# Bias terms of three graph convolutions moved into PSUM, with PSUM rings of three in place of four

## The chip, the cores and the metric

The kernel runs on one core of one Trainium2 chip. The metric is device time in microseconds (us), as the median of several runs. One more execution was taken with the hardware profiler; all rows below are from it.

The core has five engines with a queue each: TensorE (PE in the rows; its weight loads are PEld), VectorE (DVE), ScalarE (ACT), GpSimd (POOL) and SyncE (SP). An engine works through its queue in order and meets the others by semaphores. SBUF is the working memory; PSUM, in eight banks, is where TensorE writes.

## What is computed

A graph network on 50,000 nodes with 128 features and 25,000 edges sorted by destination. A relational block of two layers comes first, and then a block of three graph convolutions, which alone the change touches:

```python
def _graph_conv(h, edge_fea, src, dst, inv_sqrt_deg, W, b, residual, act):
    m = h[src] + edge_fea
    agg = jax.ops.segment_sum(m, dst, num_segments=h.shape[0])
    rst = agg @ W + b
    rst = rst * inv_sqrt_deg
    if residual:
        rst = rst + h
    if act:
        rst = jax.nn.relu(rst)
    return rst

h = _graph_conv(node_fea, edge_fea, src, dst, inv_sqrt_deg, W0, b0, True, True)
h = _graph_conv(h, edge_fea, src, dst, inv_sqrt_deg, W1, b1, True, True)
h = _graph_conv(h, edge_fea, src, dst, inv_sqrt_deg, W2, b2, False, False)
```

All tensors are float32. The bias enters as `b * inv_sqrt_deg`, one scaled copy per node, and for nodes without incoming edges as `b` alone.

## The kernel before

The program first computes node rows, slot tables and the two relational layers; after those come `conv(3)`, `conv(4)` and `conv(5)`, one after the other, each a block of its own with a barrier behind it. The edges are cut into 196 tiles of 128 (`TILES`), the tiles into 28 groups of seven (`U`). Every engine's queue is written out by hand: a loop over steps t, in which an engine works on tile t minus a fixed skew. The skews are T = 3 (transposes), SCAN = 4, W = 6, FOLD = 7 and OUT = 8.

For tile n, in the order in which data flows:

- GpSimd gathers 128 source rows into `state` by an indirect DMA (L1034 in convolution 3, L1038 in 4 and 5), at most 14 tiles ahead of the transposes (`t_done`). In convolution 5 it also scatters the result rows of tile n - 8 (L1044) behind the gather of tile n.
- TensorE transposes the gathered rows and the edge features and adds them in PSUM, `t_ps[n % PS]` (L1155, L1157).
- VectorE runs a segmented sum along the edges, the scan (L1102), from `t_ps` into `agg_t[n % PS]`. Its other inputs are the 8-bit `joins` and one column of the tile before.
- TensorE multiplies the sums with the weights into `p_ps[n % PS]` (L1164), as two passes.
- VectorE scales that, adds the residual with the bias in it and writes `out_h` (L1120).

So `t_ps`, `agg_t` and `p_ps` are rings of `PS` = 4 slots, and the eight PSUM banks are taken by the four `t_ps` and the four `p_ps`. Three waits guard the slots: a transpose waits for the scan PS tiles back, a scan for the weight matmul PS tiles back, a weight matmul for the output PS tiles back.

Once per group: ScalarE writes seven scaled copies of the bias into `shift` (L1135), VectorE adds them to the loaded residual rows `res` (L1110, the fold, 896 columns). In convolutions 3 and 4 VectorE also adds the bias to the nodes' own rows in `state` (L1127) and ScalarE applies the relu to both (L1140, L1143). SyncE loads edge features and residual rows a group at a time and stores the outputs.

Of the kernel before, what the change touches and what calls it, by code (L numbers as in the profile page):

```python
# [19 lines left out]
ACT = mybir.ActivationFunctionType  # L20
F32 = mybir.dt.float32
# [3 lines left out]
P = 128  # L25
# [5 lines left out]
U = 7  # L31
RING = 2 * U
# [5 lines left out]
NP = DGROUPS * DG * P  # L38
PAD_NODE = N
GROUPS = TILES // U  # L40
PS = 4
PUT = 8
HALF = TILES // 2
SKIP = float(1 << 20)
# [30 lines left out]
def wait_for(eng, sem, value):  # L75

    if isinstance(value, int) and value <= 0:
        return
    eng.wait_ge(sem, value)  # L79
# [13 lines left out]
class Program:  # L93
# [868 lines left out]
    def conv(self, layer):  # L962


        nc, last_layer = self.nc, layer == 5
        with ExitStack() as ctx:
            def sb(name, shape, dt=F32):
                return ctx.enter_context(nc.sbuf_tensor(f"c{layer}_{name}", shape, dt))
# [3 lines left out]
            def sem(name):  # L972
                sems.append(nc.alloc_semaphore(f"c{layer}_{name}"))
                return sems[-1]
# [1 line left out]
            state = self.state  # L976
            edge = sb("edge", [P, RING, P])
            res = sb("res", [P, RING, P])
            shift = sb("shift", [P, RING, P])
            agg_t = sb("agg_t", [P, PS, P])  # L980
            out_h = sb("out_h", [P, RING, P])
            t_ps = [ctx.enter_context(nc.psum_tensor(f"c{layer}_t_ps{i}", [P, 512], F32)) for i in range(PS)]
            p_ps = [ctx.enter_context(nc.psum_tensor(f"c{layer}_p_ps{i}", [P, 512], F32)) for i in range(PS)]

            is_slot = sb("is_slot", [P, TILES]) if layer == 3 else None
            slot_f = sb("slot_f", [P, TILES]) if layer == 3 else None
# [4 lines left out]
            res_loaded = [sem(f"res_loaded{i}") for i in range(2)]  # L991
            out_stored = [sem(f"out_stored{i}") for i in range(2)]
            joins_loaded = [sem(f"joins_loaded{i}") for i in range(2)]
            t_done, agg_set, p_done, out_set, out_relu, local_set, local_relu, shift_set, res_set = (
                sem("t_done"), sem("agg_set"), sem("p_done"), sem("out"),
                sem("out_relu"), sem("local"), sem("local_relu"), sem("shift"), sem("res_set"))
            ctx.callback(self.free, sems)
            block = ctx.enter_context(nc.Block())

# [3 lines left out]
            residual = {3: self.h2_table[NP:NP + EP, :], 4: self.h3_table, 5: self.x2_slots}[layer]  # L1003
            w, bias = self.gw[layer - 3], self.gb[layer - 3]

            T, SCAN, W, OUT = 3, 4, 6, 8
            FOLD = OUT - 1
            DRAIN = OUT + U + 2

            def at(t, skew):  # L1010

                return t - skew if 0 <= t - skew < TILES else None

            def half_at(t, skew):

                n = at(t, skew)
                return n // U if n is not None and n % U == 0 else None

            def half(t, g):
                return t[:, g % 2 * U:(g % 2 + 1) * U, :].rearrange("p k c -> p (k c)")  # L1020
# [8 lines left out]
            @block.gpsimd  # L1029
            def _(pool):  # L1030
                def gather(n):
                    wait_for(pool, t_done, n - RING + 1)
                    if layer == 3:
                        pool.indirect_dma_start(state[:, n, :], None, source[:, :],  # L1034
                                                bass.IndirectOffsetOnAxis(ap=idx[:, n:n + 1], axis=0)).then_inc(gathered[n % RING], 16)
                    else:

                        pool.indirect_dma_start(state[:, n, :], None, source[:, :],  # L1038
                                                bass.IndirectOffsetOnAxis(ap=idx[:, n:n + 1], axis=0),
                                                bounds_check=EP - 1, oob_is_err=False).then_inc(gathered[n % RING], 16)  # L1040

                def scatter(n):
                    wait_for(pool, out_set, n + 1)
                    pool.indirect_dma_start(self.out[:, :], bass.IndirectOffsetOnAxis(ap=self.end_idx[:, n:n + 1], axis=0),  # L1044
                                            out_h[:, n % RING, :], None, bounds_check=NP - 1,
                                            oob_is_err=False).then_inc(scattered[n % RING], 16)

                for n in range(TILES + PUT):
                    if n < TILES:
                        gather(n)  # L1050
                    if last_layer and n >= PUT:
                        scatter(n - PUT)
                if last_layer:
                    for r in range(RING):
                        pool.wait_ge(scattered[r], 16 * TURNS)  # L1055
# [27 lines left out]
            @block.vector  # L1083
            def _(v):
                if layer == 3:
                    nc.vector.tensor_scalar(is_slot[:, :], self.state_idx[:, :], float(NP), None, ALU.is_ge)
                    nc.vector.tensor_scalar(slot_f[:, :], self.state_idx[:, :], SKIP - float(NP), None, ALU.add).then_inc(pick, 1)
                    v.wait_ge(pick, 1)
                    nc.vector.scalar_tensor_tensor(out=self.slot_idx[:, :], in0=is_slot[:, :], scalar=-SKIP, in1=slot_f[:, :],
                                                   op0=ALU.mult, op1=ALU.add).then_inc(pick, 1)  # L1090
                for t in range(TILES + DRAIN):
                    n = at(t, SCAN)
                    if n is not None:
                        s, prev = n % PS, (n - 1) % PS

                        end = P - 1 if (n - 1) % 2 == 0 else 0
                        v.wait_ge(t_done, n + 1)
                        if layer == 3:
                            v.wait_ge(joins_loaded[n // U % 2], 16 * (n // RING) + 16)
                        wait_for(v, p_done, n - PS + 1)  # L1100
                        wait_for(v, agg_set, n)
                        nc.vector.tensor_tensor_scan(along(agg_t[:, s, :], n), along(self.joins[:, n * P:(n + 1) * P], n),  # L1102
                                                     along(t_ps[s][:, 0:P], n), agg_t[:, prev, end:end + 1] if n else 0.0,
                                                     ALU.mult, ALU.add).then_inc(agg_set, 1)
                    g = half_at(t, FOLD)
                    if g is not None:

                        v.wait_ge(res_loaded[g % 2], 16 * (g // 2) + 16)
                        v.wait_ge(shift_set, U * g + U)
                        nc.vector.tensor_tensor(half(res, g), half(res, g), half(shift, g), ALU.add).then_inc(res_set, 1)  # L1110
                    n = at(t, OUT)
                    if n is not None:
                        s, r = n % PS, n % RING
                        v.wait_ge(p_done, n + 1)
                        v.wait_ge(res_set, n // U + 1)
                        if last_layer:
                            wait_for(v, scattered[r], 16 * (n // RING))
                        else:
                            wait_for(v, out_stored[r // U], 16 * (n // RING))
                        nc.vector.scalar_tensor_tensor(out=out_h[:, r, :], in0=p_ps[s][:, 0:P], scalar=self.isd_col[:, n:n + 1],  # L1120
                                                       in1=res[:, r, :], op0=ALU.mult, op1=ALU.add).then_inc(out_set, 1)
                    g = half_at(t, OUT + U)
                    if g is not None and not last_layer:

                        v.wait_ge(t_done, U * g + U)
                        own = state[:, U * g:U * g + U, :]
                        nc.vector.tensor_tensor(own, own, bias[:, None, :].broadcast_to([P, U, P]), ALU.add).then_inc(local_set, 1)  # L1127

            @block.scalar
            def _(act):  # L1130
                for t in range(TILES + DRAIN):
                    n = at(t, 0)
                    if n is not None:
                        wait_for(act, res_set, n // U - 1)
                        nc.scalar.activation(shift[:, n % RING, :], bias[:, :], ACT.Copy,  # L1135
                                             scale=self.isd_col[:, n:n + 1]).then_inc(shift_set, 1)
                    g = half_at(t, OUT + U)
                    if g is not None and not last_layer:
                        act.wait_ge(out_set, U * g + U)
                        nc.scalar.activation(half(out_h, g), half(out_h, g), ACT.Relu).then_inc(out_relu, 1)  # L1140
                        act.wait_ge(local_set, g + 1)
                        own = state[:, U * g:U * g + U, :].rearrange("p k c -> p (k c)")
                        nc.scalar.activation(own, own, ACT.Relu).then_inc(local_relu, 1)  # L1143
# [77 lines left out]
```

## Time and profile before

| | us |
|---|---|
| median of 3 runs | 2693.74 (2693.3 to 2697.85) |
| profiled execution, its own time | 2693.82 |
| span of its instructions | 2692.1 |
| GpSimd busy in the span | 2008.7 (75%) |
| TensorE busy (matmuls) | 1858.4 (69%) |
| VectorE busy | 1714.3 (64%) |
| ScalarE busy | 1190.5 (44%) |

The span runs from the first to the last instruction. Busy shares are means over stages with different limits; the three convolutions take the last 1110 us of the span. GpSimd's time is that of writing out the DMAs that it issues, not that of moving their data. "PEclk" in a row is the granted clock of TensorE as a share of its full 2.4 GHz, so 0.50 is 1.2 GHz.

### The profile page before, as it was taken

The numbers are of one execution on the slowest core, as the hardware profiler recorded it, in microseconds if no ns is written. First come the engines' busy times: TensorE is split into PE (matmuls) and PEld (weight loads), VectorE is DVE, ScalarE is ACT, GpSimd is POOL, SyncE is SP. The second block draws the span as 40 slices with busy tenths as digits, with TensorE's granted clock in tenths as the row PEclk, the third lists the DMA queues.
The fourth block names the chain that finished last, engine by engine and source line by source line (L and its number), as shares of the span: only waits on it lengthen the run. The fifth ranks groups of instructions, "written<-read, shape, count | busy, mean of one in ns | idle before, by whom it ended". The sixth has DMA issues, their size and how long they took to land. (4 is left out here: it accounts for less than half of the span.)

```text
span 2692.1 us, 47834 instructions
## 1 busy us (share of the span) xinstructions
PE 1858.4 (69%) x9807; PEld 1552.6 (58%) x9807; DVE 1714.3 (64%) x6274; ACT 1190.5 (44%) x3555; POOL 2008.7 (75%) x1974
## 2 busy tenths in 40 slices
PE   5777888378888887999999965665556544344443
PEld 4666677357777775788888855554555433232332
DVE  6777999456666665888888866666666633333332
ACT  5787999411111112787777743443343411110100
POOL 7777777667777775777777757776777677777777
PEclk9999999789999998999999976766666755555555
DMA  9999888343444443444444446665455432222221
GB/s 205 228 257 235 306 291 303 141 131 122 134 134 128 134 134 100 138 150 148 160 153 139 159 138 199 204 206 169 147 159 149 148 96 71 83 72 81 76 77 49
DMA packets 268514, 414.00 MB, mean 154 GB/s; under 512 B 53504, under 2 KB 141342, under 8 KB 268372
## 3 DMA queue, kind: packets, MB, share of 16 engines
q1 hardware_dynamic: 200226, 324.80, 39.0%
q0 software_dynamic: 62784, 85.13, 12.2%
q10 hardware_dynamic: 5362, 2.57, 0.5%
q14 instruction: 101, 0.83, 0.1%
q8 instruction: 41, 0.67, 0.1%
HBM read 250.01 MB, written 180.46 MB: 160 GB/s over the span
## 5 line engine op out<-in xcount | busy, mean ns | idle before, releaser
L937 PE MATMUL r_y_ps<-w,r_ht_masked 128*128 128x256 f32 x3136 | 750.4, 383 | 0.0
L1155 PE MATMUL c_t_ps<-ident,state 128*128 128x128 f32 x588 | 251.3, 427 | 550.2 <-DMA state<-h_table,slot_idx 433.3
L1102 DVE TENSOR_TENSOR_SCAN c_agg_t<-joins,c_agg_t,c_t_ps 128x128 f32<-128x128 uint8 x585 | 278.4, 476 | 525.2 <-PE c_t_ps L1157 520.5
L937 PEld LDWEIGHTS r_y_ps<-w,r_ht_masked 128*128 128x128 f32 x3136 | 572.0, 193 | 62.9 <-issue 0.2
L1038 POOL DMA_INDIRECT state<-h_table,slot_idx x392 | 421.6, 1075 | 138.8 <-issue 92.7
L1155 PEld LDWEIGHTS c_t_ps<-ident,state 128*128 128x128 f32 x588 | 113.7, 193 | 637.6 <-DMA state<-h_table,slot_idx 509.6
L1135 ACT ACTIVATE c_shift<-gb,isd_col 128x128 f32<-128x128 f32 x588 | 180.0, 387 | 447.2 <-DVE c_res L1110 438.2
L1164 PE MATMUL c_p_ps<-gw,c_agg_t 128*128 128x128 f32 x1176 | 346.1, 395 | 7.8 <-DVE c_out_h L1120 7.7
L881 ACT ACTIVATE r_odd<-r_y_ps,odd_col 128x128 f32<-128x128 f32 x392 | 143.9, 367 | 418.3 <-PE r_y_ps L937 414.8
L1164 PEld LDWEIGHTS c_p_ps<-gw,c_agg_t 128*128 128x128 f32 x1176 | 295.7, 309 | 14.3 <-DVE c_agg_t L1102 10.7
L777 DVE SCALAR_TENSOR_TENSOR r_msg<-r_a_ps,join_col,r_msg 128x128 f32<-128x128 f32 x390 | 136.6, 350 | 248.1 <-PE r_a_ps L930 245.9
L1034 POOL DMA_INDIRECT state<-h_table,state_idx x196 | 209.2, 1067 | 81.2 <-issue 39.6
L1044 POOL DMA_INDIRECT result<-c_out_h,end_idx x196 | 214.5, 1094 | 60.2 <-issue 52.3
L709 POOL DMA_INDIRECT r_src_h<-p_table,r_idx_now x196 | 196.3, 1001 | 74.4 <-issue 46.0
L609 POOL DMA_INDIRECT state_idx<-row_of_node,src_c x196 | 200.7, 1024 | 67.3 <-issue 57.9
L602 POOL DMA_INDIRECT row_of_node<-slot_ids,end_idx x196 | 197.3, 1007 | 62.3 <-issue 47.0
L711 POOL DMA_INDIRECT r_dst_row<-in_x,r_idx_now x196 | 194.8, 994 | 59.8 <-issue 53.4
L709 POOL DMA_INDIRECT r_src_h<-h_table,r_idx_now x196 | 185.7, 947 | 72.0 <-issue 56.1
L1157 PE MATMUL c_t_ps<-ident,c_edge 128*128 128x128 f32 x588 | 232.7, 396 | 0.0
L711 POOL DMA_INDIRECT r_dst_row<-p_table,r_idx_now x196 | 185.4, 946 | 59.8 <-issue 47.9
L1120 DVE SCALAR_TENSOR_TENSOR c_out_h<-c_p_ps,isd_col,c_res 128x128 f32<-128x128 f32 x588 | 192.4, 328 | 0.2
L946 PE MATMUL r_t_ps<-ident,r_src_h 128*128 128x128 f32 x392 | 114.3, 292 | 105.2 <-DMA r_src_h<-h_table,r_idx_now 59.2
(116 smaller groups left out, 3959.7 us busy)
## 6 DMA issues: line engine op xcount, KB each, us to landing
h_table<-h_ring SPq DMA_DIRECT2D x196, 256.0 KB
c_edge<-in_edge SPq DMA_DIRECT2D x84, 448.0 KB
x_ring<-in_x SPq DMA_DIRECT2D x98, 256.0 KB
p_table<-p_out_ring SPq DMA_DIRECT2D x98, 256.0 KB
result<-res_ring SPq DMA_DIRECT2D x98, 256.0 KB
r_pair_bc<-pairs SPq DMA_DIRECT2D x56, 448.0 KB
c_res<-h_table SPq DMA_DIRECT2D x56, 448.0 KB
h_table<-c_out_h SPq DMA_DIRECT2D x56, 448.0 KB
```

Of the source, the lines that this page charges most:

```text
L602: pool.indirect_dma_start(self.row_of_node[:, :], bass.IndirectOffsetOnAxis(ap=self.end_idx[:, n:n + 1], axis=0), slot_ids[:, n:n + 1], No ...
L609: pool.indirect_dma_start(self.state_idx[:, n:n + 1], None, self.row_of_node[:, :], bass.IndirectOffsetOnAxis(ap=src_c[:, n:n + 1], axis=0 ...
L709: pool.indirect_dma_start(src_h[:, j, :], None, src_table[:, :], bass.IndirectOffsetOnAxis(ap=idx_now[:, j, 0:1], axis=0)).then_inc(src_go ...
L711: pool.indirect_dma_start(dst_row[:, j, :], None, dst_table[:, :], bass.IndirectOffsetOnAxis(ap=idx_now[:, j, 1:2], axis=0)).then_inc(dst_ ...
L937: last = nc.tensor.matmul(y_ps[s][:, 0:2 * P], ht_masked[:, (j - Y) % 7, q, :], w[:, 2 * q:2 * q + 2, :].rearrange("c r o -> c (r o)"), st ...
L1034: pool.indirect_dma_start(state[:, n, :], None, source[:, :], bass.IndirectOffsetOnAxis(ap=idx[:, n:n + 1], axis=0)).then_inc(gathered[n % ...
L1038: pool.indirect_dma_start(state[:, n, :], None, source[:, :], bass.IndirectOffsetOnAxis(ap=idx[:, n:n + 1], axis=0), bounds_check=EP - 1, ...
L1044: pool.indirect_dma_start(self.out[:, :], bass.IndirectOffsetOnAxis(ap=self.end_idx[:, n:n + 1], axis=0), out_h[:, n % RING, :], None, bou ...
L1102: nc.vector.tensor_tensor_scan(along(agg_t[:, s, :], n), along(self.joins[:, n * P:(n + 1) * P], n), along(t_ps[s][:, 0:P], n), agg_t[:, p ...
L1155: nc.tensor.matmul(t_ps[s][:, 0:P], state[:, n, :], self.ident[:, :], start=True, stop=False, is_transpose=True)
L1157: nc.tensor.matmul(t_ps[s][:, 0:P], edge[:, r, :], self.ident[:, :], start=False, stop=True, is_transpose=True).then_inc(t_done, 1)
L1164: nc.tensor.matmul(p_ps[s][:, 0:P], agg_t[:, s, :], w[:, :], start=True, stop=True).then_inc(p_done, 1)
```

## The change

`PS` goes from 4 to 3, so six banks hold the rings. The two banks that this gives hold the bias: `shift_ps` with the scaled copies of four tiles (`PART`), and `bias_ps` with the plain one, which ScalarE copies there once per convolution. The fold is cut in two, for the first four and the last three tiles of a group, since only four copies have room; ScalarE writes the copies of a part once the part before has been folded. OUT goes from 8 to 9, and with it FOLD from 7 to 8; ScalarE's copies move from step 0 to step 4. The own rows' addition reads `bias_ps`. Nothing else in the program reads `PS`.

```diff
-PS = 4
+PS = 3
+PART = 4
...
-            shift = sb("shift", [P, RING, P])
...
+            shift_ps = ctx.enter_context(nc.psum_tensor(f"c{layer}_shift_ps", [P, PART, P], F32))
+            bias_ps = ctx.enter_context(nc.psum_tensor(f"c{layer}_bias_ps", [P, 512], F32))
...
-            T, SCAN, W, OUT = 3, 4, 6, 8
+            T, SCAN, SHIFT, W, OUT = 3, 4, 4, 6, 9
...
+            def part_of(n):
+
+                return 2 * (n // U) + (n % U >= PART)
...
-                        v.wait_ge(res_loaded[g % 2], 16 * (g // 2) + 16)
-                        v.wait_ge(shift_set, U * g + U)
-                        nc.vector.tensor_tensor(half(res, g), half(res, g), half(shift, g), ALU.add).then_inc(res_set, 1)
+                        r, size = n % RING, PART if n % U == 0 else U - PART
+                        v.wait_ge(res_loaded[n // U % 2], 16 * (n // RING) + 16)
+                        v.wait_ge(shift_set, n + size)
+                        nc.vector.tensor_tensor(res[:, r:r + size, :], res[:, r:r + size, :], shift_ps[:, 0:size, :],
+                                                ALU.add).then_inc(res_set, 1)
...
-                        nc.vector.tensor_tensor(own, own, bias[:, None, :].broadcast_to([P, U, P]), ALU.add).then_inc(local_set, 1)
+                        nc.vector.tensor_tensor(own, own, bias_ps[:, None, 0:P].broadcast_to([P, U, P]), ALU.add).then_inc(local_set, 1)
...
+                if not last_layer:
+                    nc.scalar.activation(bias_ps[:, 0:P], bias[:, :], ACT.Copy).then_inc(bias_kept, 1)
...
-                        wait_for(act, res_set, n // U - 1)
-                        nc.scalar.activation(shift[:, n % RING, :], bias[:, :], ACT.Copy,
+                        wait_for(act, res_set, part_of(n))
+                        nc.scalar.activation(shift_ps[:, n % U % PART, :], bias[:, :], ACT.Copy,
```

VectorE in convolution 3 before, some way into it. The digit behind `t_ps` or `p_ps` is the ring slot; the listing prints the scan (L1102) under the name SCALAR_TENSOR_TENSOR, as it does the output (L1120).

```order
L1102 SCALAR_TENSOR_TENSOR c3_agg_t<-joins,c3_agg_t,c3_t_ps1 128x128
L1110 TENSOR_TENSOR c3_res<-c3_res,c3_shift 128x896
L1120 SCALAR_TENSOR_TENSOR c3_out_h<-c3_p_ps1,isd_col,c3_res 128x128
L1102 SCALAR_TENSOR_TENSOR c3_agg_t<-joins,c3_agg_t,c3_t_ps2 128x128
L1120 SCALAR_TENSOR_TENSOR c3_out_h<-c3_p_ps2,isd_col,c3_res 128x128
L1127 TENSOR_TENSOR state<-state,gb0 128x896
L1102 SCALAR_TENSOR_TENSOR c3_agg_t<-joins,c3_agg_t,c3_t_ps3 128x128
L1120 SCALAR_TENSOR_TENSOR c3_out_h<-c3_p_ps3,isd_col,c3_res 128x128
```

VectorE at the same place now (the scan is L1109, the fold L1118, the output L1129, the own rows L1137):

```order
L1109 SCALAR_TENSOR_TENSOR c3_agg_t<-joins,c3_agg_t,c3_t_ps2 128x128
L1118 TENSOR_TENSOR c3_res<-c3_res,c3_shift_ps 128x512
L1129 SCALAR_TENSOR_TENSOR c3_out_h<-c3_p_ps0,isd_col,c3_res 128x128
L1109 SCALAR_TENSOR_TENSOR c3_agg_t<-joins,c3_agg_t,c3_t_ps0 128x128
L1129 SCALAR_TENSOR_TENSOR c3_out_h<-c3_p_ps1,isd_col,c3_res 128x128
L1137 TENSOR_TENSOR state<-state,c3_bias_ps 128x896
L1109 SCALAR_TENSOR_TENSOR c3_agg_t<-joins,c3_agg_t,c3_t_ps1 128x128
L1129 SCALAR_TENSOR_TENSOR c3_out_h<-c3_p_ps2,isd_col,c3_res 128x128
```

Before, an output behind a scan has the scan's slot number: it is the tile four back in a ring of four. Now it has the next number: it is the tile five back in a ring of three.

TensorE in convolution 3 before, from the same part of it:

```order
L1155 MATMUL c3_t_ps1<-ident,state 128x128
L1157 MATMUL c3_t_ps1<-ident,c3_edge 128x128
L1164 MATMUL c3_p_ps2<-gw0,c3_agg_t 128x128
L1155 MATMUL c3_t_ps2<-ident,state 128x128
L1157 MATMUL c3_t_ps2<-ident,c3_edge 128x128
L1164 MATMUL c3_p_ps3<-gw0,c3_agg_t 128x128
```

TensorE there now:

```order
L1167 MATMUL c3_t_ps0<-ident,state 128x128
L1169 MATMUL c3_t_ps0<-ident,c3_edge 128x128
L1176 MATMUL c3_p_ps0<-gw0,c3_agg_t 128x128
L1167 MATMUL c3_t_ps1<-ident,state 128x128
L1169 MATMUL c3_t_ps1<-ident,c3_edge 128x128
L1176 MATMUL c3_p_ps1<-gw0,c3_agg_t 128x128
```

The order of TensorE's work stays: the transposes of tile n, then the weight matmul of tile n - 3. Only the slots move: the two now have the same number.

## Rows read from the trace of the kernel before

**Rows 1.** Busy time by stretch, one per convolution; the columns are in its head line.

```profile
core 0: us, PE busy (x) PEld busy (x) DVE busy (x) ACT busy (x) POOL busy (x), PEclk, DMA share, GB/s
1581.90:1860.80 278.90, 164.96 (x784) 143.96 (x784) 185.91 (x449) 110.71 (x254) 209.21 (x196) 0.68 0.66 197
1860.80:2151.30 290.50, 166.70 (x784) 149.63 (x784) 187.37 (x448) 110.72 (x254) 221.36 (x197) 0.68 0.50 151
2151.30:2692.10 540.80, 216.18 (x784) 160.22 (x784) 169.73 (x420) 59.49 (x194) 414.71 (x392) 0.50 0.27 76
```

**Rows 2.** GpSimd's groups by line: busy us, mean ns | idle before, releasers.

```profile
L1038 POOL DMA_INDIRECT state<-h_table,slot_idx x392 | 421.6, 1075 | 138.8 <-issue 92.7 <-PE c_t_ps L1157 21.3 <-POOLq L117 19.9
L1044 POOL DMA_INDIRECT result<-c_out_h,end_idx x196 | 214.5, 1094 | 60.2 <-issue 52.3 <-DVE c_out_h L1120 5.8 <-DMA result<-c_out_h,end_idx 1.2
L1034 POOL DMA_INDIRECT state<-h_table,state_idx x196 | 209.2, 1067 | 81.2 <-issue 39.6 <-POOLq L117 21.7 <-PE c_t_ps L1157 19.8
```

**Rows 3.** Single lines of GpSimd: ns min/median/max, first and last start.

```profile
L1034 POOL DMA_INDIRECT state<-h_table,state_idx x196: 943/947/1852, 1581.9 to 1848.9; - x196
L1038 POOL DMA_INDIRECT state<-h_table,slot_idx x392: 993/1022/1916, 1860.9 to 2673.1; - x196
L1044 POOL DMA_INDIRECT result<-c_out_h,end_idx x196: 972/1008/1757, 2163.3 to 2684.7; - x196
```

**Rows 4.** Timeline, convolution 3: start us, us, instruction [idle before it].

```profile
1649.05 1.07 DVE L1110 TENSOR_TENSOR c_res<-c_res,c_shift 128x896 f32<-128x896 f32 x1
...
1649.27 1.67 POOL L1034 DMA_INDIRECT state<-h_table,state_idx  x1 [0.30 <-issue]
...
1650.04 0.34 DVE L1120 SCALAR_TENSOR_TENSOR c_out_h<-c_p_ps,isd_col,c_res 128x128 f32<-128x128 f32 x1
```

**Rows 5.** Who waited for whom in convolution 3: total us, times, longest us.

```profile
PE c_t_ps L1155 <- DMA state<-h_table,state_idx: 109.3, 56, 15.9
...
PE c_p_ps L1164 <- DVE c_out_h L1120: 5.4, 11, 0.9
```

**Rows 6.** Timeline of the program's first stage, ahead of the convolutions.

```profile
130.34 0.97 POOL L602 DMA_INDIRECT row_of_node<-slot_ids,end_idx  x1 [0.30 <-issue]
...
130.50 0.68 DVE L400 TENSOR_TENSOR x_ring<-p_ps,b 128x512 f32<-128x512 f32 x1
```

**Rows 7.** VectorE's groups by line and shape.

```profile
L1110 DVE TENSOR_TENSOR c_res<-c_res,c_shift 128x896 f32<-128x896 f32 x84 | 89.7, 1067 | 0.0
...
L400 DVE TENSOR_TENSOR x_ring<-p_ps,b 128x512 f32<-128x512 f32 x98 | 66.4, 677 | 0.0
...
L1127 DVE TENSOR_TENSOR state<-state,gb 128x896 f32<-128x896 f32 x56 | 60.6, 1082 | 0.0
```

**Rows 8.** Timeline, one tile of convolution 5.

```profile
2406.15 0.42 PE L1157 MATMUL c_t_ps<-ident,c_edge 128*128 128x128 f32 x1
2406.16 0.55 PEld L1164 LDWEIGHTS c_p_ps<-gw,c_agg_t 128*128 128x128 f32 x2
2406.37 0.63 PE L1164 MATMUL c_p_ps<-gw,c_agg_t 128*128 128x128 f32 x2
2406.61 0.48 DVE L1102 TENSOR_TENSOR_SCAN c_agg_t<-joins,c_agg_t,c_t_ps 128x128 f32<-128x128 uint8 x1 [3.22 <-PE c_t_ps L1157]
...
2407.01 0.33 DVE L1120 SCALAR_TENSOR_TENSOR c_out_h<-c_p_ps,isd_col,c_res 128x128 f32<-128x128 f32 x1
```

**Rows 9.** Timeline of convolution 3 where a weight matmul waited for an output.

```profile
1614.22 0.32 DVE L1120 SCALAR_TENSOR_TENSOR c_out_h<-c_p_ps,isd_col,c_res 128x128 f32<-128x128 f32 x1
...
1614.66 0.30 PEld L1164 LDWEIGHTS c_p_ps<-gw,c_agg_t 128*128 128x128 f32 x2 [0.85 <-DVE c_agg_t L1102]
1614.69 0.46 PE L1164 MATMUL c_p_ps<-gw,c_agg_t 128*128 128x128 f32 x2 [0.64 <-DVE c_out_h L1120]
```

**Rows 10.** Busy time by stretch, two in a row within convolution 3.

```profile
1657.80:1661.20 3.40, 3.40 (x18) 3.40 (x18) 2.88 (x7) 0.31 (x1) 2.48 (x4) 0.54 0.23 61
1661.30:1664.60 3.30, 1.64 (x12) 1.17 (x11) 3.30 (x9) 2.62 (x7) 2.65 (x3) 1.00 0.79 257
```

**Rows 11.** The first transpose (ns min/median/max, first start); convolution 3's last outputs.

```profile
L1155 PE MATMUL c_t_ps<-ident,state x588: 272/421/477, 1588.8 to 2676.3; 128*128 128x128 f32 x196
...
1853.93 1.66 DVE L1120 SCALAR_TENSOR_TENSOR c_out_h<-c_p_ps,isd_col,c_res 128x128 f32<-128x128 f32 x5
```

More of the change, by code:

```diff
@@ L993, in conv @@
             joins_loaded = [sem(f"joins_loaded{i}") for i in range(2)]
-            t_done, agg_set, p_done, out_set, out_relu, local_set, local_relu, shift_set, res_set = (
+            t_done, agg_set, p_done, out_set, out_relu, local_set, local_relu, shift_set, res_set, bias_kept = (
                 sem("t_done"), sem("agg_set"), sem("p_done"), sem("out"),
-                sem("out_relu"), sem("local"), sem("local_relu"), sem("shift"), sem("res_set"))
+                sem("out_relu"), sem("local"), sem("local_relu"), sem("shift"), sem("res_set"),
+                sem("bias_kept"))
             ctx.callback(self.free, sems)
@@ L1104, in _ @@
                                                      ALU.mult, ALU.add).then_inc(agg_set, 1)
-                    g = half_at(t, FOLD)
-                    if g is not None:
-                        v.wait_ge(res_loaded[g % 2], 16 * (g // 2) + 16)
-                        v.wait_ge(shift_set, U * g + U)
-                        nc.vector.tensor_tensor(half(res, g), half(res, g), half(shift, g), ALU.add).then_inc(res_set, 1)
+                    n = at(t, FOLD)
+                    if n is not None and n % U in (0, PART):
+                        r, size = n % RING, PART if n % U == 0 else U - PART
[3 more added lines that the diff above has]
+                                                ALU.add).then_inc(res_set, 1)
                     n = at(t, OUT)
@@ L1114, in _ @@
                         v.wait_ge(p_done, n + 1)
-                        v.wait_ge(res_set, n // U + 1)
+                        v.wait_ge(res_set, part_of(n) + 1)
                         if last_layer:
@@ L1125, in _ @@
                         v.wait_ge(t_done, U * g + U)
+                        v.wait_ge(bias_kept, 1)
                         own = state[:, U * g:U * g + U, :]
-                        nc.vector.tensor_tensor(own, own, bias[:, None, :].broadcast_to([P, U, P]), ALU.add).then_inc(local_set, 1)
+                        nc.vector.tensor_tensor(own, own, bias_ps[:, None, 0:P].broadcast_to([P, U, P]), ALU.add).then_inc(local_set, 1)
             @block.scalar
             def _(act):
+                if not last_layer:
+                    nc.scalar.activation(bias_ps[:, 0:P], bias[:, :], ACT.Copy).then_inc(bias_kept, 1)
                 for t in range(TILES + DRAIN):
-                    n = at(t, 0)
+                    n = at(t, SHIFT)
                     if n is not None:
-                        wait_for(act, res_set, n // U - 1)
-                        nc.scalar.activation(shift[:, n % RING, :], bias[:, :], ACT.Copy,
+                        wait_for(act, res_set, part_of(n))
+                        nc.scalar.activation(shift_ps[:, n % U % PART, :], bias[:, :], ACT.Copy,
                                              scale=self.isd_col[:, n:n + 1]).then_inc(shift_set, 1)
```

## The prediction

> **What bounds the kernel now.** The change touches nothing outside the three convolutions, so I read first the busy time by stretch, with one stretch for each: 278.9, 290.5 and 540.8 us [rows 1]. In all three GpSimd is the busiest engine, and it issues one indirect DMA per tile in convolutions 3 and 4 (the gather) and two in convolution 5 (gather and scatter). An undisturbed one takes 0.947 us in convolution 3, 1.02 in the gathers of the other two and 1.008 us in the scatter, by the medians, and 0.30 us lie before each [rows 2 to 4]. So GpSimd can give a tile every 1.25 us in convolution 3, 1.32 us in convolution 4 and 2.63 us in convolution 5; over 196 tiles that is 245, 259 and 515 us, most of each stretch. The waits agree: TensorE's transposes in convolution 3 wait 109.3 us for gathers to land, and its matmul with the weights waits for VectorE's output only 5.4 us, in 11 waits [rows 5].
>
> Some of GpSimd's DMAs take longer. The group of convolution 3 is busy 209.2 us where 196 at the median would be 185.6, an excess of 23.6 us; that of convolutions 4 and 5 holds 421.6 us against 392 x 1.022 = 400.6, an excess of 21.0; the scatters 214.5 against 196 x 1.008 = 197.6, an excess of 16.9 [rows 2, 3]. The timeline shows where: a DMA of 1.67 us lies beside the 1.07 us addition at L1110 [rows 4], which reads two SBUF tensors, as L1127 does. An addition with one input in PSUM (L400, 0.68 us) lies inside a GpSimd DMA of 0.97 us [rows 6], which is in the range of the undisturbed ones. So the change removes a real cost: at most 23.6 + 21.0 + 16.9 = 62 us.
>
> **The change part by part.**
>
> *Operands in PSUM.* All two-SBUF additions in the convolutions go. The fold of 896 columns becomes one of 512 and one of 384. L400 has the 512 shape with one PSUM input: 0.677 us. The 384 lies between three quarters of that and all of it, 0.51 to 0.68; I take 0.55, as a fixed start is part of any. Together 1.23 us per seven tiles where L1110 takes 1.067 [rows 7]. The addition to the own rows keeps its 1.08 us, its length being the same. No row has ScalarE writing PSUM; its rows end below at the present copies and above at twice them. ScalarE is busy 110.7 of 278.9 us in convolution 3 [rows 1], so even twice as long copies stay hidden. That they now start only when the previous part has been folded leaves them three tiles' time; I cost it at nothing, and if that cover were gone the fold, and with it every output, would wait. The one extra copy per convolution for the bias runs before the first gather lands: nothing.
>
> *Rings of three, and OUT one step later.* This is the part that counts, and the diff shows it only together with the order of the queues. Write T(n), W(n) for TensorE's transposes and its matmul with the weights, S(n) for VectorE's scan, O(n) for its output. Three waits form a circle:
>
> - W(n) writes a ring slot that O must have read: O(n-4) before, O(n-3) after.
> - S(n) writes a slot of the aggregate that W must have read: W(n-4) before, W(n-3) after.
> - On VectorE's queue O(n-4) stood right behind S(n); now O(n-5) does, so O(n-3) stands behind S(n+2).
>
> Before: W(n) frees S(n+4), and O(n) behind it frees W(n+4). One lap of the circle carries four tiles. After: W(n-1) frees S(n+2), behind S(n+2) stands O(n-3), and O(n-3) frees W(n). One lap carries **one** tile: scan, output and matmul of every tile run in series, VectorE and TensorE taking turns. T(n+3) stands between W(n-1) and W(n) on TensorE and runs while VectorE works, so it adds nothing.
>
> The price of a lap comes from the timeline. At the lower level of the clock (a tile of convolution 5) [rows 8]: start of the scan to start of the output 2406.61 to 2407.01, 0.39 to 0.40; the output 0.33; the matmul from the start of its first weight load, 2406.16, to its end at 2406.37 + 0.63, 0.84; from the end of a TensorE matmul (2406.15 + 0.42) to the scan that waits for it, 0.04. From the end of an output to the weight load that waited for it: 1614.22 + 0.32 to 1614.66, 0.12 [rows 9]. Sum: 0.39 + 0.33 + 0.12 + 0.84 + 0.04 = 1.72 us. The two folds stand between scan and output, and each starts its successor about 0.08 us before its own end, as L1110 does (1649.05 to 1650.04 for 1.07) [rows 4]: (1.23 - 0.16)/7 = 0.15 us a tile. The addition to the own rows runs while the matmul does: begun as the output ends and with the same overlap behind it, it lets the next scan start 0.33 + 1.0 = 1.33 us after the output's start, no later than the 0.33 + 0.12 + 0.84 + 0.04 = 1.33 of the path through TensorE. So **1.87 us per tile** at the lower level, against 1.42 and 1.48 us now (278.9 and 290.5 over 196).
>
> At the full level the matmul takes 1614.66 to 1614.69 + 0.46, 0.49 us [rows 9]: 1.37 + 0.15, and the own addition now sticks out by 1.33 - 0.98 = 0.35 us in seven tiles, 0.05: 1.57 us per tile. That too is slower than now.
>
> *Which level.* In convolutions 3 and 4 the granted clock is 0.68 on average, in convolution 5 it is 0.50 [rows 1]. The full level (2.4 GHz) comes after a run of tiles worked off back to back: TensorE busy 3.40 of 3.40 us, then 1.00 granted in the next 3.3 us [rows 10]. In convolution 5, where every tile's matmuls stand apart, it stays at 1.2 GHz. The circle allows no back-to-back run any more, whatever lies ready. I take the lower level.
>
> The Trainium skill, TensorE: Matmul & The Clock Gate, section "A second HAM failure mode: psum-queue depth-cycling", tells of a kernel whose TensorE paused between groups as it cycled through PSUM banks, so that the clock went to and fro between its levels. By it the convolutions would run at a mix of the two, not at the lower one; that is the second rival.
>
> *The sum.* Around the steady laps lie, in convolution 3 as now, some 6.9 us from the first gather to the first transpose and 5.3 us from the last output, which ends at 1853.93 + 1.66, to the next convolution's first gather [rows 3, 11]; the first nine tiles come at GpSimd's 1.25 us, ahead of the circle, which gives 9 x 0.62 = 5.6 us back. Convolution 3: 196 x 1.87 + 6.6 = 373 us, up 94. Convolution 4, with a first transpose about 1 us sooner: 372 us, up 82. Convolution 5: GpSimd needs 2.63 us per tile, above the lap's 1.87, so it stays the bound. Behind the scatter of tile n-8 all later gathers queue; it comes right after gather n and now needs the scan of tile n-3 instead of n-4, and the gather of n-3 ended three tiles, about 7.9 us, earlier: enough for 1.87 us of lap and a landing. It gains its stalls: 17 us less. Together +94 + 82 - 17 = +159 us on the profiled execution's 2693.8 us, which is the median of the runs (2693.74): **2853 us**. GpSimd's lost stalls in convolutions 3 and 4 are worth nothing there, since it will stand waiting for transposed tiles. An error of 0.03 us in the lap is 12 us in the sum.
>
> **The rivals.**
>
> *Full clock.* Lap 1.57: the nine early tiles give back 2.9 us, so convolution 3 is 196 x 1.57 + 6.9 + 5.3 - 2.9 = 317 (+38), convolution 4 316 (+26), convolution 5 -17: 2741 us. For it: convolutions 3 and 4 reach that level often today [rows 1]. Against: no runs of tiles.
>
> *A mix of both levels.* The clock rises now and then and falls again, as in convolutions 3 and 4 today; half of the time at each level gives (2853 + 2741)/2 = 2797 us. For it speaks the 0.68 of today, against it the even spacing of a circle. This is where the section of the Trainium skill named above would lead.
>
> *The other side: rings of three are slack enough, and GpSimd stays the bound in all three.* Then the 62 us of stalls go and nothing comes: 2632 us. It decides at a lap of 1.25 to 1.32 us; below that the circle costs nothing. Against it: even the full-clock lap without the folds is 1.37. It needs the output to overlap the scan, or a matmul that is released earlier than the queue order says. The Trainium skill, Perfetto Trace Analysis, section "Matmuls", asks that independent groups rotate through PSUM banks, so that reading one out overlaps the next; three banks still rotate, and by that rule this case would hold.
>
> *The stalls stay in convolution 5,* because what delays GpSimd is the addition's write or its length, not its second input: 2853 + 17 = 2870 us. Against it L400 [rows 6].
>
> **How the numbers follow.** Lower clock 0.60; mix 0.17; full clock 0.08; stalls stay 0.06; GpSimd-bound 0.06; a sum that comes out near zero 0.03. The prediction is 2853 us. The range must leave out at most 0.2: from 2750 (the mix at three quarters full clock is 2769) to 2880 (stalls stay, with 10 us of error in the lap); left out are the full clock, the fast case and zero, 0.17. A measurement of this kernel tells about 0.2% from no change; by the cases faster 0.06, same 0.03, slower 0.91.
>
> **What would show it.** In the profile after: GpSimd's gathers at 0.95 to 1.02 us on average (else the first part is wrong), but with idle time before them that ends at TensorE's transposes; TensorE's matmul with the weights waiting for VectorE's output in nearly every tile of convolutions 3 and 4, instead of 11 times; scans there about 1.87 us apart on average; the clock at 0.50 in all three; convolution 5 some 17 us shorter. The prediction is wrong if scans still come in bursts well under 1.3 us apart, if TensorE still mostly waits for gathers, or if the clock is full.

## The result, and the profile after

| | before | after |
|---|---|---|
| median of the runs, us | 2695.8 (2693.3 to 2699.25, 4 runs) | 2891.94 (2890.57 to 2893.85, 4 runs) |
| ratio, 95% interval | | 1.0729 (1.0715 to 1.0742) |
| span of the profiled execution, us | 2692.1 | 2889.6 |
| GpSimd busy, us | 2008.7 | 1942.0 |
| VectorE busy, us | 1714.3 | 1741.8 |

The kernel became slower by 196 us where 157 to 159 were forecast, and its time lies 12 us above the range. Busy time by stretch, one stretch per convolution, answers to [rows 1]:

```profile
core 0: us, PE busy (x) PEld busy (x) DVE busy (x) ACT busy (x) POOL busy (x), PEclk, DMA share, GB/s
1585.00:1986.70 401.70, 233.66 (x784) 161.00 (x784) 199.52 (x477) 111.99 (x254) 184.82 (x197) 0.50 0.48 137
1986.70:2364.90 378.20, 232.95 (x784) 160.92 (x784) 199.53 (x476) 111.80 (x254) 195.61 (x196) 0.50 0.40 116
2364.90:2889.60 524.70, 225.83 (x784) 159.81 (x784) 171.38 (x448) 60.71 (x194) 397.33 (x392) 0.50 0.27 78
```

| stretch, us | before | forecast | after |
|---|---|---|---|
| convolution 3 | 278.9 | 373 | 401.7 |
| convolution 4 | 290.5 | 372 | 378.2 |
| convolution 5 | 540.8 | 524 | 524.7 |

The stretches add +122.8 + 87.7 - 16.1 = 194.4 us. Another 3.1 us lie ahead of them: the first gather of convolution 3 starts at 1585.0 instead of 1581.9. In the other kernels below, whose program up to there is the same, it starts between 1580.3 and 1587.9, so this is the scatter of the stages ahead. The granted clock is 0.50 in all three stretches.

GpSimd's single lines (ns min/median/max, first and last start), to [rows 3]; in the changed kernel L1041 gathers in convolution 3, L1045 in 4 and 5, and L1051 scatters:

```profile
L1041 POOL DMA_INDIRECT state<-h_table,state_idx x196: 939/942/1032, 1585.0 to 1948.8; - x196
...
L1045 POOL DMA_INDIRECT state<-h_table,slot_idx x392: 993/1000/1029, 1986.7 to 2870.0; - x196
...
L1051 POOL DMA_INDIRECT result<-c_out_h,end_idx x196: 972/1008/1022, 2377.6 to 2882.3; - x196
```

The longest is 1.03 us, where it was 1.76 to 1.92. The stalls are gone, and not because the DMAs keep clear of the additions. In the timelines of the two kernels, 130 DMAs of the three convolutions before start while one of the two-SBUF additions runs, and all 109 that took more than 1.2 us are among them. In the changed kernel 86 start while an addition with one operand in PSUM runs, and none of them takes more than 1.02 us. Here is one in convolution 4, begun 0.47 us into an own rows' addition that is as long as before:

```profile
2104.06 1.08 DVE L1137 TENSOR_TENSOR state<-state,c_bias_ps 128x896 f32<-128x896 f32 x1
...
2104.53 1.00 POOL L1045 DMA_INDIRECT state<-h_table,slot_idx  x1 [1.33 <-PE c_t_ps L1169]
```

So it is the second SBUF operand that matters, and not the length of the addition or its write into SBUF. Who waited for whom in convolution 3 (total us, times, longest), to [rows 5]; L1167 and L1169 are the transposes, L1176 the weight matmul, L1109 the scan, L1129 the output:

```profile
PEld c_p_ps L1176 <- DVE c_agg_t L1109: 225.1, 191, 1.8
DVE c_agg_t L1109 <- PE c_p_ps L1176: 180.9, 162, 1.1
POOL state L1041 <- PE c_t_ps L1169: 167.6, 161, 1.7
PE c_p_ps L1176 <- DVE c_out_h L1129: 154.2, 191, 1.5
...
PE c_t_ps L1167 <- DMA state<-h_table,state_idx: 16.8, 2, 15.5
```

The waits have turned round. The weight matmul waits for the output 191 times instead of 11, the scan waits for the weight matmul 162 times, GpSimd waits for transposed tiles, and the transposes hardly wait for gathers. One lap of convolution 3, from the timeline:

```profile
1700.33 0.48 DVE L1109 TENSOR_TENSOR_SCAN c_agg_t<-joins,c_agg_t,c_t_ps 128x128 f32<-128x128 uint8 x1 [1.12 <-PE c_p_ps L1176]
1700.73 0.32 DVE L1129 SCALAR_TENSOR_TENSOR c_out_h<-c_p_ps,isd_col,c_res 128x128 f32<-128x128 f32 x1
...
1701.17 0.50 PEld L1176 LDWEIGHTS c_p_ps<-gw,c_agg_t 128*128 128x128 f32 x2 [1.02 <-DVE c_agg_t L1109]
1701.20 0.77 PE L1176 MATMUL c_p_ps<-gw,c_agg_t 128*128 128x128 f32 x2 [0.65 <-DVE c_out_h L1129]
...
1702.17 0.48 DVE L1109 TENSOR_TENSOR_SCAN c_agg_t<-joins,c_agg_t,c_t_ps 128x128 f32<-128x128 uint8 x1 [1.12 <-PE c_p_ps L1176]
```

Scan, output and matmul follow one another with nothing beside them: 0.40 to the output, 0.32, 0.12 to the weight load, 0.80 to the end of the matmul (1701.97), and then 0.20 until the scan starts. The lap is 1702.17 - 1700.33 = 1.84 us without a fold; 1.72 was forecast. It is typical: 0.20 or 0.21 us lie between matmul and scan in all 162 places of convolution 3 where the scan is listed as waiting for the matmul. The same hop in convolution 4:

```profile
2102.53 0.50 PEld L1176 LDWEIGHTS c_p_ps<-gw,c_agg_t 128*128 128x128 f32 x2 [1.50 <-DVE c_agg_t L1109]
2102.56 0.77 PE L1176 MATMUL c_p_ps<-gw,c_agg_t 128*128 128x128 f32 x2 [1.13 <-DVE c_out_h L1129]
...
2103.42 0.48 DVE L1109 TENSOR_TENSOR_SCAN c_agg_t<-joins,c_agg_t,c_t_ps 128x128 f32<-128x128 uint8 x1 [1.01 <-issue]
```

From 2102.56 + 0.77 = 2103.33 to 2103.42 it is 0.09 us. The folds, by line and shape, take 662 + 529 ns = 1.19 us where 1.23 was taken, and ScalarE's copies keep them waiting for 0.6 us in all:

```profile
L1118 DVE TENSOR_TENSOR c_res<-c_res,c_shift_ps 128x512 f32<-128x512 f32 x84 | 55.6, 662 | 0.0
L1118 DVE TENSOR_TENSOR c_res<-c_res,c_shift_ps 128x384 f32<-128x384 f32 x84 | 44.5, 529 | 0.6 <-ACT c_shift_ps L1147 0.6
```

### The profile page after: what moved, and what is told of

It reads as the page before. It is cut to its first block and busy times, and to the rows that moved or that the text cites. A ratio compares the mean times of both kernels' runs of the same rounds, so it can differ in the third digit from the quotient of the medians.

```text
span 2889.6 us, 48064 instructions
## 1 busy us (share of the span) xinstructions
PE 2005.5 (69%) x9807; PEld 1586.9 (55%) x9807; DVE 1741.8 (60%) x6358; ACT 1194.3 (41%) x3557; POOL 1942.0 (67%) x1974
## 5 line engine op out<-in xcount | busy, mean ns | idle before, releaser
L1109 DVE TENSOR_TENSOR_SCAN c_agg_t<-joins,c_agg_t,c_t_ps 128x128 f32<-128x128 uint8 x585 | 280.4, 479 | 691.6 <-PE c_p_ps L1176 558.4
L1176 PE MATMUL c_p_ps<-gw,c_agg_t 128*128 128x128 f32 x1176 | 428.0, 468 | 299.0 <-DVE c_out_h L1129 298.4
L1045 POOL DMA_INDIRECT state<-h_table,slot_idx x392 | 395.8, 1010 | 279.0 <-PE c_t_ps L1169 130.0
L1147 ACT ACTIVATE c_shift_ps<-gb,isd_col 128x128 f32<-128x128 f32 x588 | 187.5, 357 | 912.3 <-DVE c_res L1118 909.7
L1176 PEld LDWEIGHTS c_p_ps<-gw,c_agg_t 128*128 128x128 f32 x1176 | 301.8, 317 | 453.2 <-DVE c_agg_t L1109 444.4
L1167 PE MATMUL c_t_ps<-ident,state 128*128 128x128 f32 x588 | 257.8, 438 | 309.6 <-DMA state<-h_table,slot_idx 290.9
L1167 PEld LDWEIGHTS c_t_ps<-ident,state 128*128 128x128 f32 x588 | 126.1, 214 | 366.0 <-DMA state<-h_table,slot_idx 347.4
L1041 POOL DMA_INDIRECT state<-h_table,state_idx x196 | 184.8, 943 | 202.3 <-PE c_t_ps L1169 167.6
L1169 PE MATMUL c_t_ps<-ident,c_edge 128*128 128x128 f32 x588 | 247.5, 421 | 0.0
L1051 POOL DMA_INDIRECT result<-c_out_h,end_idx x196 | 197.2, 1006 | 61.5 <-issue 57.2
L1129 DVE SCALAR_TENSOR_TENSOR c_out_h<-c_p_ps,isd_col,c_res 128x128 f32<-128x128 f32 x588 | 194.0, 331 | 1.2 <-PE c_p_ps L1176 1.1
```

What stands on the lines that cost most here:

```text
L1167: nc.tensor.matmul(t_ps[s][:, 0:P], state[:, n, :], self.ident[:, :], start=True, stop=False, is_transpose=True)
L1169: nc.tensor.matmul(t_ps[s][:, 0:P], edge[:, r, :], self.ident[:, :], start=False, stop=True, is_transpose=True).then_inc(t_done, 1)
L1176: nc.tensor.matmul(p_ps[s][:, 0:P], agg_t[:, s, :], w[:, :], start=True, stop=True).then_inc(p_done, 1)
```

## The experiments

The theory is the prediction's circle: with rings of three and OUT = 9 together a lap carries one tile. Its rivals are that three slots are too few whatever the order, that the later output costs, and that the bias terms in PSUM cost. Four kernels take the parts apart; a fifth, with rings of four and the operands in PSUM, does not fit into the eight banks. They were timed beside 13 runs of the kernel before, with a median of 2693.29 us.

**The skew alone** (before, rings of four; FOLD, which is OUT - 1 in the program, moves with OUT here and below):

```diff
-            T, SCAN, W, OUT = 3, 4, 6, 8
+            T, SCAN, W, OUT = 3, 4, 6, 9
```

> The kernel before with OUT = 9 (and FOLD = 8) alone: rings of four, bias terms in SBUF. Circle theory: the output of n-4 stands behind the scan of n+1, which needs the matmul of n-3: three tiles per lap, no change, 2696 us (2685 to 2710). Rival (the later output by itself delays stores, loads or scatters): slower by more than 0.5%.

Measured: 2695.24 us, ratio to before 1.0006 (0.999 to 1.0023). The later output costs nothing.

**Rings of three alone** (before, OUT = 8, bias terms in SBUF):

```diff
-PS = 4
+PS = 3
```

> The kernel before with PS = 3 alone: OUT stays 8, bias terms stay in SBUF. Circle theory: two tiles per lap, still under GpSimd's pace, so no change: 2696 us (2685 to 2710), with the 1.6 us DMAs of GpSimd still there. Rival 1 (three slots are too few): well above, 2790 or more.

Measured: 2676.29 us, ratio 0.9930 (0.9913 to 0.9946). Three slots are enough; the rival falls. But the theory expected no change, and the kernel is 17 us faster. By stretch:

```profile
1584.60:1868.80 284.20, 183.54 (x784) 145.71 (x784) 190.52 (x449) 110.74 (x254) 210.78 (x196) 0.61 0.65 193
1868.80:2155.20 286.40, 182.94 (x784) 150.47 (x784) 189.89 (x448) 110.66 (x254) 215.50 (x196) 0.60 0.51 153
2155.20:2677.80 522.60, 216.07 (x784) 160.78 (x784) 170.04 (x420) 59.49 (x195) 396.62 (x392) 0.50 0.28 79
```

In convolutions 3 and 4 GpSimd is still busy 211 and 216 us, so the stalls are there, as expected. But convolution 5 takes 522.6 us instead of 540.8, although its folds still add two SBUF operands. The last experiment goes after that.

**Rings of three and the skew, bias terms left in SBUF:**

```diff
-PS = 4
+PS = 3
...
-            T, SCAN, W, OUT = 3, 4, 6, 8
+            T, SCAN, W, OUT = 3, 4, 6, 9
```

> The kernel before with PS = 3 and OUT = 9, bias terms left in SBUF: the circle without the PSUM operands. Circle theory: one tile per lap, 1.84 us in convolution 3 and 1.73 in convolution 4 plus 0.99/7 = 0.14 for the undivided fold, so 2892 - 392 x 0.013 + 17 (the stalls of GpSimd in convolution 5 are back) = 2904 us (2890 to 2915). In convolutions 3 and 4 the stalls are back too but cost nothing, as GpSimd waits there. Rival 2 (operands in PSUM carry a part of the 196 us): well under, 2850 or less.

Measured: 2887.6 us, ratio 1.0716 (1.0698 to 1.0734). Two edits, of which one costs nothing and the other gains 17 us, together cost 194 us. The operands in PSUM have no part in the slowdown. The time is 16 us under the expected one because convolution 5 again comes without its stalls:

```profile
1584.80:1985.30 400.50, 232.09 (x784) 160.53 (x784) 198.34 (x449) 110.75 (x254) 206.98 (x196) 0.50 0.46 137
1985.30:2361.30 376.00, 232.84 (x784) 161.06 (x784) 198.18 (x448) 110.65 (x254) 211.99 (x196) 0.50 0.39 117
2361.30:2885.70 524.40, 228.59 (x784) 159.31 (x784) 170.01 (x420) 59.50 (x195) 396.40 (x392) 0.50 0.27 79
```

In convolutions 3 and 4 GpSimd is busy 207 and 212 us here and 185 and 196 in the changed kernel [first table of stretches above], and the stretches are within 2.2 us of each other: the stalls cost nothing where GpSimd waits.

**The changed kernel without the skew:**

```diff
-            T, SCAN, SHIFT, W, OUT = 3, 4, 4, 6, 9
+            T, SCAN, SHIFT, W, OUT = 3, 4, 4, 6, 8
```

> The changed kernel with OUT back at 8, rings of three and all bias terms in PSUM kept. Theory (a circle of waits that carries one tile per lap): with OUT = 8 the output of tile n-3 stands behind the scan of n+1, which needs the weight matmul of n-2, so a lap carries two tiles. A lap of 1.84 us in convolution 3 and 1.73 in convolution 4 is then 0.92 and 0.86 us per tile, with 0.15 for the folds under GpSimd's 1.25 and 1.31, so GpSimd is the bound again and its stalls are gone: 2696 - 62 = 2634 us (2620 to 2650). Rival 1 (a ring of three slots is too short whatever the skew): no change against the changed kernel, about 2890. Rival 2 (the bias terms in PSUM, with ScalarE's copies tied to the folds, cost the time): also about 2890.

Measured: 2633.81 us, ratio 0.9777 (0.9761 to 0.9793), on the expected 2634. One digit takes 258 us off the changed kernel, and the result beats both. By stretch:

```profile
1585.10:1842.40 257.30, 172.48 (x784) 134.46 (x784) 190.91 (x477) 111.87 (x254) 185.04 (x196) 0.69 0.72 213
1842.40:2109.60 267.20, 181.88 (x784) 142.93 (x784) 189.94 (x476) 111.82 (x254) 195.26 (x196) 0.63 0.55 164
2109.60:2632.00 522.40, 216.81 (x784) 160.63 (x784) 171.87 (x448) 60.71 (x194) 396.39 (x392) 0.50 0.28 79
```

Convolutions 3 and 4 are at GpSimd's pace, 1.31 and 1.36 us per tile with their ends, and the clock is granted above 0.50 again. Together:

| us | OUT = 8 | OUT = 9 |
|---|---|---|
| rings of four, SBUF | 2693.3 | 2695.2 |
| rings of three, SBUF | 2676.3 | 2887.6 |
| rings of three, PSUM | 2633.8 | 2891.9 |

The operands in PSUM give 42 us where GpSimd is the bound, and nothing where the circle is. So the forecast's rival of a kernel bound by GpSimd, 2632 us, describes the kernel with OUT = 8.

Next, the size of the lap. The hop from matmul to scan was 0.04 us in the prediction, 0.20 in convolution 3 and 0.09 in convolution 4. The scan has four waits in convolution 3 and three in the others; the one for the transposes is listed first. Two kernels move the waits.

**Wait for joins once per group** (changed kernel):

```diff
-                        if layer == 3:
+                        if layer == 3 and n % U == 0:
                             v.wait_ge(joins_loaded[n // U % 2], 16 * (n // RING) + 16)
```

> The changed kernel, but the scan of convolution 3 waits for the load of joins only at the first tile of a group, not at all seven. Theory (the hop from the weight matmul's end to the scan is 0.205 us in convolution 3 and 0.093 in convolution 4 because its waits take two entries of VectorE's queue there and one here): six tiles in seven lose 0.11 us, 196 x 6/7 x 0.112 = 19 us, so 2892 - 19 = 2873 us (2866 to 2880). Rival (the longer hop comes from the busier memory traffic of convolution 3): no change, 2892.

Measured: 2870.0 us, ratio 1.0653 (1.0629 to 1.0677), 22 us under the changed kernel. Convolution 3 goes from 401.7 to 384.0 us, and its hop to 1700.93 - (1700.07 + 0.77) = 0.09. The rival, that busier memory traffic makes the hop longer, falls:

```profile
1700.07 0.77 PE L1176 MATMUL c_p_ps<-gw,c_agg_t 128*128 128x128 f32 x2 [1.13 <-DVE c_out_h L1129]
1700.93 0.48 DVE L1109 TENSOR_TENSOR_SCAN c_agg_t<-joins,c_agg_t,c_t_ps 128x128 f32<-128x128 uint8 x1 [1.01 <-issue]
```

**The wait for the weight matmul first** (changed kernel):

```diff
+                        wait_for(v, p_done, n - PS + 1)
                         v.wait_ge(t_done, n + 1)
                         if layer == 3:
                             v.wait_ge(joins_loaded[n // U % 2], 16 * (n // RING) + 16)
-                        wait_for(v, p_done, n - PS + 1)
                         wait_for(v, agg_set, n)
```

> The changed kernel with the scan's wait for the weight matmul listed first, ahead of the one for the transposes, so that it is the wait which the scan itself carries. Theory (the hop is that of the late wait's place; a wait that the scan itself carries took 0.04 us before): 0.205 and 0.093 become 0.04, 196 x 0.165 + 196 x 0.053 = 43 us, so 2892 - 43 = 2849 us (2838 to 2860), with convolution 5 unchanged. Rival (the hop is that of a two-pass matmul's end, longer than that of a transpose, whatever the place of the wait): no change, 2892.

Measured: 2846.53 us, ratio 1.0559 (1.0535 to 1.0583), 45 us under the changed kernel; the rival falls. The trace shows why the place counts. VectorE's queue holds semaphore entries ahead of the scan, and the scan itself carries only the wait that is listed first. In the changed kernel's convolution 3 the wait for the matmul is in an entry of its own, behind it stands a second entry, and then comes the scan: the entries start at 1702.01 and 1702.08 and the scan at 1702.17 us in the lap shown above. In convolution 4 the matmul's wait is in the only entry, and here the scan carries it itself. The stretches, and a lap of 1707.41 - 1705.74 = 1.67 us with a hop of 0.04:

```profile
1587.50:1955.70 368.20, 232.31 (x784) 160.28 (x784) 198.42 (x477) 112.02 (x254) 184.85 (x197) 0.50 0.51 149
1955.70:2322.30 366.60, 232.12 (x784) 160.44 (x784) 198.40 (x476) 111.83 (x254) 195.05 (x196) 0.50 0.41 120
```

```profile
1704.93 0.77 PE L1176 MATMUL c_p_ps<-gw,c_agg_t 128*128 128x128 f32 x2 [0.48 <-DVE c_out_h L1129]
1705.74 0.48 DVE L1109 TENSOR_TENSOR_SCAN c_agg_t<-joins,c_agg_t,c_t_ps 128x128 f32<-128x128 uint8 x1 [0.95 <-PE c_p_ps L1176]
...
1707.41 0.48 DVE L1109 TENSOR_TENSOR_SCAN c_agg_t<-joins,c_agg_t,c_t_ps 128x128 f32<-128x128 uint8 x1 [0.95 <-PE c_p_ps L1176]
```

Now the clock. **Two more matmuls per tile** (changed kernel), whose results nobody reads:

```diff
+                        for _ in range(2):
+                            nc.tensor.matmul(t_ps[s][:, P:2 * P], edge[:, r, :], w[:, :], start=True, stop=True)
                         nc.tensor.matmul(t_ps[s][:, 0:P], state[:, n, :], self.ident[:, :],
```

> The changed kernel with two matmuls more per tile ahead of the transposes, into unread columns of the tile's own slot: extra work whose results nobody uses. Theory (the laps of the circle run at the lower clock because TensorE works in short spells with gaps): with the gaps filled the granted clock rises to 1.00 in convolutions 3 and 4, the weight matmul takes 0.49 instead of 0.80 us, and a lap with its share of folds and own rows is 1.72 instead of 2.00 us in convolution 3 and 1.62 instead of 1.89 in convolution 4: 2892 - 196 x (0.28 + 0.27) = 2784 us (2770 to 2810). Rival (the clock stays at 0.50): the extra work sticks out by 0.13 us a lap, 2943 us.

Measured: 2788.75 us, ratio 1.0347 (1.0326 to 1.0369): with more work for TensorE the kernel is 103 us faster. The clock is what does it, 0.97 instead of 0.50 in convolutions 3 and 4. The two passes of the weight matmul take 0.46 us there in place of 0.77 (medians), in the middle of the lap:

```profile
1587.90:1937.20 349.30, 223.21 (x1568) 182.41 (x1568) 197.29 (x477) 112.02 (x254) 184.94 (x197) 0.97 0.54 157
1937.20:2264.40 327.20, 222.81 (x1568) 182.11 (x1568) 197.25 (x476) 111.83 (x254) 195.13 (x196) 0.97 0.46 135
2264.40:2790.80 526.40, 338.04 (x1568) 291.70 (x1568) 171.42 (x448) 60.70 (x194) 396.41 (x392) 0.66 0.27 78
```

```profile
1700.89 0.46 PE L1178 MATMUL c_p_ps<-gw,c_agg_t 128*128 128x128 f32 x2 [0.41 <-DVE c_out_h L1129]
```

Even so it stays slower than before, as the prediction had it for a circle at full clock.

Last, the 17 us of convolution 5. In [rows 4] the DMA of 1.67 us started 0.22 us after the fold had begun, and ended 0.82 us after the fold's end. With rings of three alone, in convolution 5, the timeline shows:

```profile
2378.18 1.00 POOL L1044 DMA_INDIRECT result<-c_out_h,end_idx  x1 [0.31 <-issue]
2378.36 1.07 DVE L1110 TENSOR_TENSOR c_res<-c_res,c_shift 128x896 f32<-128x896 f32 x1
...
2379.49 1.02 POOL L1038 DMA_INDIRECT state<-h_table,slot_idx  x1 [0.30 <-issue]
```

Here the fold begins 0.18 us behind the start of a scatter and ends at 2379.43, before the next DMA starts: no DMA is longer than usual. Counted over convolution 5, 27 DMAs of the kernel before took more than 1.2 us, and each had started while a fold ran; with rings of three alone there is none, and the folds fall into DMAs that are already under way. With rings of three the scan of n waits for the weight matmul of n - 3, which TensorE does after the transposes of n, so scan and fold come later against GpSimd's beat. **That wait alone**, in convolution 5 of the kernel before, with rings of four:

```diff
-                        wait_for(v, p_done, n - PS + 1)
+                        wait_for(v, p_done, n - PS + (2 if last_layer else 1))
```

> The kernel before with one wait changed: in convolution 5 alone, the scan of tile n also waits for the weight matmul of n-3 (it waited for n-4). Rings of four, OUT = 8, bias terms in SBUF. Theory (a DMA of GpSimd is held up only if it starts while a two-SBUF addition runs; the matmul of n-3 follows the transposes of n, so the scan and the fold behind it come some 0.4 to 0.9 us later, start just behind the start of a DMA and end before the next one): the 1.6 us scatters vanish and convolution 5 loses 17 us: 2694 - 17 = 2677 us (2670 to 2684). Rival (it takes the ring of three to get rid of them, by another path): no change, 2694 us.

Measured: 2679.29 us, ratio 0.9952 (0.9938 to 0.9966), so 13 us faster, where 17 were expected. One DMA of more than 1.2 us is left in convolution 5. The scatters' group shows its whole excess gone, 196.7 us instead of 214.5 [rows 2]:

```profile
L1044 POOL DMA_INDIRECT result<-c_out_h,end_idx x196 | 196.7, 1004 | 60.2 <-issue 56.2 <-PE c_t_ps L1157 1.5 <-DVE c_out_h L1120 1.5
```

A wait more on VectorE makes the kernel faster, and the rival falls.

## Why the prediction missed its range, step by step

- **The stalls of GpSimd and their cause** held: two-SBUF additions make them, additions with one input in PSUM do not. But the row that the prediction took for the second half of this could not show it: in [rows 6] the addition starts 0.16 us after the DMA, and in that order a two-SBUF addition lengthens no DMA either. As far as that row goes it came out by luck; the evidence are the 86 DMAs of the changed kernel. Where GpSimd stayed the bound the operands in PSUM gave 2676.3 - 2633.8 = 42 us.
- **The circle of waits** held. It needs both edits, rings of three and OUT = 9; neither alone slows the kernel, and undoing the second gives 2634 us. That the output stands behind the scan of n + 2, and so in one lap with it, is what costs.
- **The step that failed** is a term of the lap: "from the end of a TensorE matmul (2406.15 + 0.42) to the scan that waits for it, 0.04". That hop was read off a wait for the transposes, which is listed first. In the changed kernel the late wait is the one for the weight matmul, listed behind others, and its hop is 0.20 us in convolution 3 and 0.09 in convolution 4: 196 x (0.16 + 0.05) = 41 us more. The matmul in turn takes 0.80 us where 0.84 was taken, 16 us less. The lap of convolution 3 is 1.84 instead of 1.72 us, 196 x 0.12 = 24 us of the 29 by which that stretch exceeds the forecast; in convolution 4 the two errors nearly cancel (1.73 for 1.72). With the wait in the place that the prediction had assumed, the kernel takes 2846.5 us, 6 under the forecast 2853.
- **What is left** is 29 - 24 = 5 us in convolution 3, 4 of the 6 us in convolution 4, and 3 us ahead of the convolutions. From the 21st tile on the scans of convolution 3 are 2.00 us apart on average, 1.84 and the 0.15 forecast for the folds, so most of the 5 us lies at the ends. The forecast let nine tiles come at GpSimd's pace and give 5.6 us back; in the timeline only the first five gaps between scans are off the rhythm, and they give back 5 x 2.00 - 6.34 = 3.7 us. The rest was not taken apart.
- **The clock** came out as forecast, at 1.2 GHz in all three: the granted clock is 0.50 throughout. The mix of levels that the Trainium skill, TensorE: Matmul & The Clock Gate, section "A second HAM failure mode: psum-queue depth-cycling", led to did not appear. That the lower level costs about 100 us is shown by the kernel with more matmuls.
- **Convolution 5** came out at 524.7 for 524, but for half a reason. The prediction gave the 17 us to the operands in PSUM; rings of three remove the stalls there without them, by moving the fold against GpSimd's beat. In the changed kernel the rings alone would have done it: with bias terms in SBUF the stretch is 524.4 us. That the operands alone would have done it there was not run, as they need the two banks.
- **The range** ended 27 us above the sum, of which 17 were for stalls that stay and 10 for the lap, which the prediction itself put at 12 us for 0.03 us of error. The hop alone was out by 0.16 and 0.05 us. A bound for it should have come from a wait of the same place, not from the nearest hop.

## What to carry to other kernels

When a ring is made shorter and a consumer is moved later in one change, write down the waits as a circle through the in-order queues and count the tiles that one lap carries: three slots cost nothing, one later step cost nothing, and both together cost 7%. In these runs a semaphore wait costs by its place among the waits of its instruction: on a serial path list first the one that ends last, and read its price from a wait in the same place. An engine's clock and its neighbour's stalls depend on when work falls, so an edit can gain or lose by moving work that it doesn't touch.

## What was not expected of the hardware

- The same semaphore wait, from the end of a matmul to the scan, took 0.04, 0.09 or 0.20 us by where it stood: in the scan itself, in the one queue entry ahead of it, or in the first of two; moving one line took 45 us off the kernel.
- Two superfluous matmuls per tile took 103 us off it, by a granted clock of 0.97 in place of 0.50.
- Whether a two-SBUF addition holds up a DMA that GpSimd issues depends on who starts first: a DMA that started 0.22 us into an addition took 1.67 us, one that had started 0.18 us ahead of it took 1.00 us, and all 196 scatters of that kernel average 1.004 us. The addition is not held up in either order: the 84 folds of the kernel before take 1.06 to 1.10 us.
